# Values before the next scores: reordering TensorE's work at each score group of a fused attention and mixture-of-experts kernel

**Profile.** The page is one execution under the profiler, slowest core; times in us unless marked ns, Lnnn a source line. Parts: engine busy times, 40 slices in busy tenths (PEclk is TensorE's granted clock), DMA queues, the critical chain, the costliest instruction groups (busy, mean ns, idle before and its releaser), DMA issues.

```text
span 396.7 us, 5586 instructions
## 1 busy us (share of the span) xinstructions
PE 335.7 (85%) x2166; PEld 109.8 (28%) x2167; DVE 128.4 (32%) x453; ACT 270.5 (68%) x321; POOL 117.5 (30%) x157
## 2 busy tenths in 40 slices
PE   7889999999999999999999999923057999997580
PEld 4422223221222121222221222203013445543240
DVE  4835123326424016222007132056301232423032
ACT  2599999999999999999999999911002233222013
POOL 9002420202002502003502003512741266655422
PEclk9999999999999999999999999995578999999777
DMA  4685379920020123000100000100102245431253
GB/s 143 181 254 120 109 269 382 321 77 1 15 71 15 43 80 113 0 2 13 42 2 0 2 0 15 40 2 1 47 24 66 86 130 158 112 109 40 64 182 107
DMA packets 23161, 34.08 MB, mean 86 GB/s; under 512 B 2702, under 2 KB 17532, under 8 KB 23004
## 3 DMA queue, kind: packets, MB, share of 16 engines
q1 hardware_dynamic: 17484, 16.62, 14.7%
q0 software_dynamic: 5216, 16.35, 12.2%
q10 hardware_dynamic: 432, 0.72, 0.6%
HBM read 13.12 MB, written 14.27 MB: 69 GB/s over the span
## 4 chain that ended last, share of the span: by engine, by line
ACT 41%; PE 38%; DVE 6%; DMA 5%; POOL 4%; issue 3%; DVEq 0%; ACTq 0%; POOLq 0%; SPq 0%
ACT probs L603 40%; PE bank L675 10%; PE s L869 7%; PE s L875 6%; PE s L666 5%; PE s L909 2%; POOL by_rank L495 2%; POOL by_slot L531 2%; PE bank L707 1%; DVE qk_max L934 1%; PE bank L693 1%; DMA v_aug<-by_slot 1%; DMA xt_sb<-in_x_t 1%; PE s L637 1%; DMA xg<-by_rank,slot_row 1%
## 5 line engine op out<-in xcount | busy, mean ns | idle before, releaser
L603 ACT ACTIVATE probs<-s 128x1024 f32<-128x1024 f32 x256 | 236.6, 1176 | 5.4 <-PE s L666 3.6
L675 PE MATMUL bank<-probs,v_aug 128*16 128x512 f32 x1024 | 134.6, 597 | 2.0 <-ACT probs L603 0.9
L613 ACT ACTIVATE probs<-s 128x512 f32<-128x512 f32 x32 | 19.1, 597 | 65.4 <-PE s L869 65.4
L495 POOL DMA_INDIRECT by_rank<-pay,row_idx x32 | 31.4, 982 | 86.3 <-DVE pay L1127 77.8
L666 PE MATMUL s<-q_all,toep 64*128 64x512 bf16 x256 | 45.6, 385 | 4.5
L666 PE MATMUL s<-q_all,k_all 64*128 64x512 bf16 x256 | 42.8, 383 | 3.5 <-ACT probs L603 1.1
L531 POOL DMA_INDIRECT by_slot<-xt_sb,meta x32 | 30.9, 967 | 25.0 <-DVE xt_sb L1217 15.1
L869 PE MATMUL s<-xt_sb,w_g 128*128 128x512 f32 x64 | 30.4, 620 | 0.9 <-DVE xt_sb L1207 0.9
L875 PE MATMUL s<-probs,w_g 128*128 128x512 f32 x64 | 29.5, 603 | 0.5 <-ACT probs L613 0.5
L675 PEld LDWEIGHTS bank<-probs,v_aug 128*16 128x16 f32 x1024 | 16.8, 94 | 41.8 <-issue 38.5
L666 PEld LDWEIGHTS s<-q_all,toep 64*128 64x128 bf16 x256 | 11.0, 92 | 60.3 <-ACT probs L603 56.6
(11 more groups left out here) (174 smaller groups left out, 290.5 us busy)
## 6 DMA issues: line engine op xcount, KB each, us to landing
by_rank<-xg POOLq DMA_DIRECT2D x1, 8580.0 KB, 28.2
w_g<-in_w SPq DMA_DIRECT2D x16, 256.0 KB, 3.0
q_all<-part SPq DMA_DIRECT2D x24, 128.0 KB, 5.0
toep<-in_bias_toeplitz SPq DMA_DIRECT2D x1, 2048.0 KB, 9.5
v_aug<-by_slot SPq DMA_DIRECT2D x4, 512.0 KB, 5.6
k_all<-part SPq DMA_DIRECT2D x12, 128.0 KB, 2.4
toep<-part SPq DMA_DIRECT2D x12, 128.0 KB, 2.9
xb<-in_x_rows POOLq DMA_DIRECT2D x1, 1024.0 KB, 7.3
```

The lines of the kernel that those rows point to most:

```text
L495: pool.indirect_dma_start(out=by_rank, in_=pay[k][:, t, :], in_offset=None, out_offset=bass.IndirectOffsetOnAxis(ap=row_idx[:, k, t:t + 1] ...
L603: nc.scalar.activation(probs[:, at:at + size, :], held[:, 0:size, :], ACT.Exp, scale=SCALE).then_inc(probs_ready, 1)
L613: nc.scalar.activation(h_t[c % 2][:, f, :], SLOTS[f], ACT.Gelu).then_inc(gelu_done, 1)
L675: last = nc.tensor.matmul(bank[OW * hh:OW * hh + VW, u % 2, :], v_aug[:, b * KC + c, h * VW:(h + 1) * VW], probs[:, (GH * m + hh) % RING, ...
```

**Old kernel.**

| what | before |
|---|---|
| time, median of 3 runs | 399.04 us (398.61 to 400.01) |
| profiled execution: time / span | 398.49 / 396.7 us |
| mean granted TensorE clock | 0.943 of full speed |
| busy, share of the span | TensorE matmul 85%, ScalarE 68%, VectorE 32%, GpSimd 30% |
| 128x1024 exponentials (L603) | 256 of them, 236.6 us busy, 5.4 us idle before them |
| value matmuls (L675) | 1024 of them, 134.6 us busy |
| score matmuls (L666) | 512 of them, 88.4 us busy |
| chain that ended last | L603 40%, L675 10%, L666 5%, the expert stage's products 13% |

**Reference program.**

```python
attn = softmax(einsum('bhsd,bhtd->bhst', q, k) * scale)      # b=2, h=16, s=t=1024, d=8
attn = attn + rel_bias[None]
out = einsum('bhst,bhtd->bhsd', attn, v)
...
x = layernorm(x + layernorm(out) * ln_gamma + ln_beta)
logits = x @ Wr.T          # top-2 of 8 experts, then the expert products
```

**Patch.** In TensorE's loop over the groups, the value product of a chunk that group g completes now comes ahead of the scores of group g + 3, together with the wait for the unit's bank at its first chunk. The odd work of `behind` still comes last, after those scores. At groups that complete no chunk the order is the same. The waits, the counts of semaphores and the number of instructions stay.

```diff
             for g in range(NGROUPS):
                 pe.wait_ge(probs_ready, g + 1)
-                if g + BUFS < NGROUPS:
-                    score_group(g + BUFS).then_inc(scores_ready, 1)
                 for m in VALUES[g]:
                     if m % KC == 0:
                         bank_is_free(m // KC)
                     value_chunk(m)
+                if g + BUFS < NGROUPS:
+                    score_group(g + BUFS).then_inc(scores_ready, 1)
+                for m in VALUES[g]:
                     behind(m // KC, m % KC)
```

**Predicted.** ScalarE's exponentials were taken to bound the score stage, TensorE the corrections and sums. Late scores, 2 us, and split score pairs, 1.3 us, gave +3.3 us, taken as 3: 402.0 us, between 399.2 and 405.8.

**After the run.** The kernel now needs 2.1% more time.

The changed kernel takes 408.35 us (median of 4 runs, 406.03 to 409.7) beside 398.89 us (398.61 to 400.01) for the kernel before: ratio 1.0207, 95% interval 1.0173 to 1.024, so about 9.5 us slower. The profiled execution took 406.03 us with a span of 404.3 us; its trace is thus 7.6 us longer than that of before.

What follows compares the result with a forecast made beforehand.

Steps and rivals of the forecast that it cites:

- the two mechanisms: In the score stage: scores made late behind a value chunk, 2 us, and odd work between score pairs, 1.3 us.
- What bounds the stage: Score stage: ScalarE's exponentials set the pace, 0.94 us each; TensorE is close behind, and the bound in corrections and sums.
- late scores behind a burst: Chunk-completing groups: slack falls from 1.5 to 0.5 us, below TensorE's lag; 0.1 to 0.4 us waiting behind a burst.
- the term for lateness: Behind bursts of odd work: new waiting for scores at 8 places or so, 0.25 us each, 2 us in all.
- the split: Corrections and sums: odd work between score pairs adds 0.09 us or more, at some 14 pieces, 1.3 us.
- The other side: Score stage: lag recovers, values and outputs come earlier, half of 3.6 us waiting goes: 397.2 us; chance of faster 0.07.

**Why the prediction was wrong.**

The direction and the two mechanisms were right; their sizes were not: 3 us were forecast and 9.5 us measured. The larger miss is the number of places at which late scores cost time.

**What bounds the stage.** It was said that ScalarE's exponentials set the pace and that TensorE bounds the chunks with corrections. That held, at a pace of 0.92 us from one exponential to the next and not 0.94, which is the mean with the last one's overlap counted in. Away from odd work twelve exponentials take 11.28 us after the change and 11.26 before, and TensorE even waits 0.24 us for ScalarE at each value chunk.

**The main cause: late scores behind a burst.** It was said that scores standing behind a value chunk leave 0.5 us of slack where there had been 1.5, and that a lag left by odd work now exceeds it. That is the main cause. With values first only at the 88 chunks without odd work the kernel took 404.14 us beside 399.02, +5.1 us. With values first at only the 43 of them that have no odd work in themselves or in the two chunks ahead it took 399.88 beside 400.57, which is no measurable difference. The loss is at the other 45, which follow odd work or lie at the start. TensorE works in program order here: in the kernel with values first only at chunks without odd work, ScalarE stood idle for the scores made at 54.01 us, while a value chunk that they don't depend on waited 0.32 us for its bank and ran 0.99 us ahead of them. (The Trainium skill, "TensorE: Matmul & The Clock Gate", section "The mechanism", says that matmuls start and end in program order; the trace agrees, since those scores start only behind the chunk.)

**The step that failed: the term for lateness.** It was sized as bursts at 8 places or so, 0.25 us each, 2 us in all; it measured 5.1 us. The price of one place was about right and their number was not. In the trace of the kernel with values first only at the 88 chunks, the largest part is lost behind the turning of the last unit's outputs, a piece of 0.59 us that stands once in each of 15 units: 3.4 us, 0.22 each. The whole change loses 3.3 us there too, and the kernel with the new order only at chunks with odd work nothing. Three long bursts of corrections and sums cost more than was said, 0.48, 0.53 and 0.37 us, and the start up to 0.8. At two of these bursts the change moved more than a value chunk ahead of the scores: it also moved the chunk's wait for its bank, 0.32 us for the copy of the last correction, and ScalarE stood 0.67 us there where it had stood 0.23.

Idle time doesn't show the loss behind the turnings. In unit 9 an exponential started 1.22 us after the one ahead of it, where before it was 0.92, and the trace has next to no idle time for the 0.30 us, as in a free stretch each exponential is recorded as 1.1 to 1.3 us and overlaps the next. At a correction a pair whose scores come one at a time takes 2.12 us and not 1.94. Over the stage ScalarE's idle time grew by 4.6 us (3.8 to 8.4) and the busy time of its 256 exponentials by 3.5 (236.6 to 240.1), 8.1 together.

**The second term that was too small: the split.** It was said that odd work between two pairs of scores costs 0.09 us or a little more, on the path at some 14 pieces, 1.3 us. It measured up to 3.2 us. A correction chunk went from 2.17 to 2.40 us, 0.23 more: 0.11 because two pairs of scores take 0.64 us and not 0.53, and 0.11 because values followed by scores take 0.98 us where values followed directly by the correction took 0.87. The old order had both cheap neighbours and the new one has neither. A kernel that only splits the pairs, with no values put ahead of scores, took 402.21 us (+3.2) and showed the same 2.39 us; with the new order only at the 40 chunks with odd work it was 402.25 us (+3.2). So it was at most 2.5 times the forecast; both kernels hold a little beside the split (some scores a value chunk later, or a wait for the bank at a unit's start). In the trace of the kernel with the new order only at the 40 chunks, 2.3 us of it come at 12 pieces, the 8 corrections and 4 others behind them: 0.19 each, twice the 0.09 that was said, at about as many pieces. The two parts add up to 8.3 us; the remainder is within their intervals (3.8 to 7.5 us and 2.2 to 3.8 us).

**The start.** The first value chunk waits for its values, 1.8 us in the changed trace, and holds scores back; the prediction hadn't this. By the ninth exponential 0.8 us were lost. Putting that one chunk back in the old order gave 408.17 us, nothing gained, but that trace had a clock at half rate there that cost 1.6 us. How much of the 0.8 us is the first chunk's stays open. With matmuls filling that wait, and the clock at 1.00, the stage was still 8.0 us longer than before, so the clock isn't the cause of the loss.

**The other side.** The way in which the kernel might have become faster was that values finish earlier and unit outputs are turned earlier. Nothing of it shows: no measured kernel was faster, and the one with early values at only harmless chunks measured the same.

**What to carry to other kernels.**

When the feeding engine is nearly as busy as the one it feeds, put first what the other engine waits for, and anything that can wait on a third engine last: lateness costs nothing while there is no lag (43 chunks, no difference) and 5 us where odd work leaves one. Count every such place, the small and regular ones too: a turning of 0.59 us in each of 15 units cost 0.22 us each time, more in all than the long bursts. Price an order by pairs of neighbours, from start to start in the trace: the same matmuls took 2.17 or 2.40 us by what stood between them. And read a stage's loss from its first and last instruction, not from the idle time, which showed 4.6 of 8.1 us here.

**What the hardware showed.**

- A chunk's value matmuls followed by a correction (both with weights of 16 columns, f32) are 0.87 us from start to start; followed by scores or a transpose 0.98 or 0.99. Four score matmuls in a row take 0.53 us and two alone 0.32.
- A 128x1024 exponential whose scores have long been there is recorded as 1.1 to 1.3 us, and the next starts 0.90 to 0.92 us after it; one that had to wait is recorded as 1.02. The mean of all fell from 1.18 us before to 1.07 with the change, though the work is the same. A delay of up to 0.3 us can thus leave no idle time.
- TensorE's granted clock fell to 0.50 (1.2 GHz) between 22 and 26 us in two of the eight traces, after a stretch with 0.78 us of work in 2; a value chunk was recorded as 1.79 us then, for 1.05. The trace of the kernel before has the same 0.78 us of work there and a clock of 1.00, so that stretch alone doesn't decide it. Earlier, from 14 to 16 us, TensorE had 0.23 and 0.35 us of work in the two traces with the dip, and 0.71 in that of the kernel before.
